# Expert choice: two steps of the dense network per tested bit, three tiles' outputs kept out of PSUM, transposes placed later in TensorE's order

## What was changed

Each tested bit is followed by two steps instead of one (`STEPS`). The outputs of tiles 0, 1 and 2 (`KEPT`) are copied by ScalarE into one of two `u` buffers, and VectorE weighs them from there. Tiles 0 to 3 are unrolled on every engine. TensorE's `turn` of tiles 0, 1 and 2 comes after expert 3 and expert 7 of tile 2 and after expert 2 of tile 3; the others stay after expert 1. `back` of tiles 0, 1 and 2 comes after expert 6 of tile 2 and after experts 1 and 6 of tile 3; the others come after expert 5. ScalarE's `store` moves with them, and GpSimd's input splits run further ahead of the `root` calls.

```diff
     E, F, CAP = 8, 512, 1024
     FC = F // P
     BITS = 30
+    KEPT = 3
+    STEPS = 2
     with ExitStack() as ctx:
         m = Mem(nc, ctx)
         wr = m.sb("wr", [P, E])
...
         off = m.sb("off", [P, 1])
         wb = [m.sb(f"wb{i}", [P, E, TOK]) for i in range(2)]
         hb = [m.sb(f"hb{i}", [P, FC, TOK]) for i in range(2)]
-        u = m.sb("e_u", [P, E, TOK])
+        u = [m.sb(f"e_u{i}", [P, E, TOK]) for i in range(2)]
         part = [m.sb(f"part{i}", [P, TOK]) for i in range(2)]
         acc = m.sb("acc", [P, TOK])
         st = m.sb("est", [P, SUB, 6])
...
         def drive(eng, unit, tail):
-            for T in range(2):
+            for T in range(4):
                 unit(T, T > 0)
-            with eng.Fori(2, TILES) as T:
+            with eng.Fori(4, TILES) as T:
                 unit(T, True)
             tail(TILES - 1)
...
                 pool.wait_ge(s["w_high"], e + 1)
                 nc.gpsimd.tensor_tensor(w1l[:, e, :], wb[0][:, e, :], w1h[:, e, :], ALU.subtract
                                         ).then_inc(s["w_split"], 1)
-            split_x(1, 1)
+            for T in range(1, 4):
+                split_x(T, T % 2)
             root(0)
-            split_x(2, 0)
+            split_x(4, 0)
             root(1)
-            with pool.Fori(1, TILES // 2 - 1) as q:
-                for i in range(2):
-                    split_x(2 * q + 1 + i, 1 - i)
-                    root(2 * q + i)
-            split_x(TILES - 1, 1)
+            root(2)
+            for T in range(5, TILES):
+                split_x(T, T % 2)
+                root(T - 2)
             root(TILES - 2)
             root(TILES - 1)
...
                 pe.wait_ge(s["gelu_done"], FC * g + f + 1)
                 if f == 0:
-                    if not isinstance(g, int) or g >= E + 2:
+                    if not isinstance(g, int) or g >= KEPT * E + 2:
                         pe.wait_ge(s["part_ready"], g - 1)
                     elif g >= 2:
                         pe.wait_ge(s["u_ready"], g - 1)
...
             def early(step):
-                e, f = step // FC, step % FC
-                hid(0, e, e, 0, f)
-                if e == 1 and f == 0:
+                g, f = step // FC, step % FC
+                hid(g // E, g, g % E, g // E, f)
+                if g == 1 and f == 0:
                     pe.wait_ge(s["w2_loaded"], 16)
-                if e >= 1:
-                    out(e - 1, e - 1, (e - 1) % 2, f)
+                if g >= 1:
+                    out(g - 1, (g - 1) % E, (g - 1) % 2, f)
             for i in range(BITS + 1):
                 pe.wait_ge(s["counted"], i + 1)
                 nc.tensor.matmul(PT[:, 0:1], same[:, :], cnt[:, :], start=True, stop=True).then_inc(s["bit_sent"], 1)
-                if i < BITS:
-                    early(i)
+                for step in range(STEPS * i, STEPS * i + (STEPS if i < BITS else 1)):
+                    early(step)
             pe.wait_ge(s["counted"], BITS + 2)
             nc.tensor.matmul(PB[:, 0:1], before[:, :], cum[:, L - 1:L], start=True, stop=True
                              ).then_inc(s["bit_sent"], 1)
-            for step in range(BITS, E * FC):
+            for step in range(STEPS * BITS + 1, 2 * E * FC):
                 early(step)
             def turn(T):
...
                     mm = nc.tensor.transpose(PB[:, j * P:(j + 1) * P], ln[:, j, :], ident[:, :])
                 mm.then_inc(s["x_turned"], 1)
-            def unit(T, ti, has_prev):
+            def unit(T, ti, turns, backs):
                 for e in range(E):
                     g = T * E + e
                     for f in range(FC):
                         hid(T, g, e, ti, f)
                     for f in range(FC):
                         out(g - 1, (e - 1) % E, (e + 1) % 2, f)
-                    if has_prev and e == 1:
-                        turn(T - 1)
-                    if has_prev and e == 4:
-                        back(T - 1)
+                    if e in backs:
+                        back(T - backs[e])
+                    if e in turns:
+                        turn(T - turns[e])
             def tail(T):
                 for f in range(FC):
...
                 turn(T)
                 back(T)
-            unit(1, 1, True)
-            with pe.Fori(1, TILES // 2) as q:
+            unit(2, 0, {3: 2, 7: 1}, {6: 2})
+            unit(3, 1, {2: 1}, {1: 2, 6: 1})
+            with pe.Fori(2, TILES // 2) as q:
                 for i in range(2):
-                    unit(2 * q + i, i, True)
+                    unit(2 * q + i, i, {1: 1}, {5: 1})
             tail(TILES - 1)
         @block.scalar
...
                 act.wait_ge(s["bit_sent"], BITS + 2)
                 nc.scalar.activation(off[:, :], PB[:, 0:1], ACT.Copy).then_inc(s["off_ready"], 1)
-            def keep_out(e):
-                act.wait_ge(s["out_done"], e + 1)
-                nc.scalar.activation(u[:, e, :], PO[e % 2][:, :], ACT.Identity, bias=b2[:, e:e + 1]
+            def keep_out(g):
+                e = g % E
+                act.wait_ge(s["out_done"], g + 1)
+                if g >= 2 * E:
+                    act.wait_ge(s["part_ready"], g - 2 * E + 1)
+                nc.scalar.activation(u[g // E % 2][:, e, :], PO[e % 2][:, :], ACT.Identity, bias=b2[:, e:e + 1]
                                      ).then_inc(s["u_ready"], 1)
             def gelu(g, e, i):
                 for f in range(FC):
-                    if isinstance(g, int) and g * FC + f == BITS:
+                    if isinstance(g, int) and g * FC + f == STEPS * BITS + 1:
                         offsets()
                     act.wait_ge(s["hid_done"], FC * g + f + 1)
                     if f == 0 and (not isinstance(g, int) or g >= 2):
...
             def unit(T, has_prev):
                 for e in range(E):
                     gelu(T * E + e, e, e % 2)
-                    if isinstance(T, int) and 1 <= T * E + e <= E:
+                    if isinstance(T, int) and 1 <= T * E + e <= KEPT * E:
                         keep_out(T * E + e - 1)
-                    if has_prev and e == 4:
-                        store(T - 1)
+                    if isinstance(T, int) and T == 3 and e == 2:
+                        store(1)
+                    if not (isinstance(T, int) and T < 2) and e == 7:
+                        store(T - (2 if isinstance(T, int) and T == 2 else 1))
             drive(act, unit, store)
...
             dve.wait_ge(s["biases_loaded"], 32)
             def weigh(T, g, e, i, ti):
-                early = isinstance(g, int) and g < E
+                early = isinstance(g, int) and g < KEPT * E
                 dve.wait_ge(s["u_ready" if early else "out_done"], g + 1)
                 if e == 0:
                     dve.wait_ge(s[f"wb_loaded{ti}"], 16 * T_half[0])
...
                 if e == 0 and (not isinstance(T, int) or T >= 1):
                     dve.wait_ge(s["acc_turned"], T)
                 if early:
-                    ins = nc.vector.tensor_tensor(dst[:, :], u[:, e, :], wb[ti][:, e, :], ALU.mult)
+                    ins = nc.vector.tensor_tensor(dst[:, :], u[ti][:, e, :], wb[ti][:, e, :], ALU.mult)
                 else:
                     ins = nc.vector.scalar_tensor_tensor(out=dst[:, :], in0=PO[i][:, :], scalar=b2[:, e:e + 1],
                                                          in1=wb[ti][:, e, :], op0=ALU.add, op1=ALU.mult)
...
                     if has_prev and e == 3:
                         apply(T - 1)
-            unit(0, 0, False)
-            unit(1, 1, True)
-            with dve.Fori(1, TILES // 2) as q:
+            for T in range(4):
+                unit(T, T % 2, T > 0)
+            with dve.Fori(2, TILES // 2) as q:
                 for i in range(2):
                     T_half[0] = q + 1
                     unit(2 * q + i, i, True)
```

## What the kernel has to compute

```python
B, L, D = 16, 256, 128; E, F, CAP = 8, 512, 1024
x_flat = layernorm(h).reshape(4096, 128)
probs = softmax(x_flat @ Wr, axis=0)             # per expert over all 4096 tokens
vals, idx = top_k(probs.T, 1024)                 # each expert takes 1024 tokens
hid = gelu(einsum('ecd,edf->ecf', x_flat[idx], W1) + b1, approximate=False)
out_e = einsum('ecf,efd->ecd', hid, W2) + b2
h = h + zeros.at[idx].add(vals * out_e)
```

## Where the time went without the edit

| what | value |
|---|---|
| median of 3 runs (lowest, highest) | 3593.43 us (3588.49, 3608.21) |
| the profiled execution: time, span | 3621.24 us, 3619.4 us |
| TensorE clock granted, mean over the span | 0.947 |
| busy over the span | PE 86%, DVE 67%, ACT 49%, POOL 50% |
| stretch 1838 to 1903 us (search): PE busy of 65 us, clock | 63.63 us, 0.89 |
| stretch 1903 to 1919 us: PE busy of 16 us, clock | 15.57 us, 1.00 |
| stretch 1919 to 1933 us: PE busy of 14 us, clock | 1.42 us, 0.70 |
| stretch 1933 to 2307 us: PE busy of 374 us, clock | 355.46 us, 0.97 |
| PE waits in this stage for `eln` (normalized tile), 8 times | 23.3 us in total |
| `wb<-token_weights`, 2048 KB, issue to landing | 13.8 us |

### One profiled run, no edit

One profiled execution on the slowest core, in us unless ns is written; L12 is line 12 of the kernel. 1 busy time (PEld: TensorE's weight loads), 2 busy tenths in 40 slices (PEclk: granted clock), 3 DMA queues, 4 the chain that ended last, 5 costly groups with the idle time before them and its releaser, 6 DMA issues. The chain is left out here.

```text
span 3619.4 us, 43054 instructions
## 1 busy us (share of the span) xinstructions
PE 3115.2 (86%) x11767; PEld 1847.6 (51%) x11767; DVE 2420.8 (67%) x4127; ACT 1782.1 (49%) x3119; POOL 1805.7 (50%) x1418
## 2 busy tenths in 40 slices
PE   8788888278888888798688999799999779999999
PEld 3334344123333333333255555477777657777777
DVE  1588887569999999999833222356665486666665
ACT  0245555166656657566223444355555434544454
POOL 0588887247776777777620000032332235555555
PEclk9999999579999999999879999899999989999999
DMA  1000000011111111111014111143333120000000
GB/s 29 0 5 9 5 9 0 28 59 70 59 70 60 69 58 70 66 62 71 35 49 84 35 46 23 55 148 123 113 135 137 59 65 4 4 4 5 4 4 7
DMA packets 69510, 175.45 MB, mean 48 GB/s; under 512 B 5673, under 2 KB 43434, under 8 KB 56706
## 3 DMA queue, kind: packets, MB, share of 16 engines
q1 hardware_dynamic: 69378, 173.84, 14.7%
HBM read 137.51 MB, written 36.31 MB: 48 GB/s over the span
## 5 line engine op out<-in xcount | busy, mean ns | idle before, releaser
L774 POOL TENSOR_TENSOR hc<-hs,Cs 128x1024 f32<-128x1024 f32 x256 | 602.7, 2358 | 236.3 <-DVE hs L1190 227.7
L1190 DVE TENSOR_TENSOR_SCAN hs<-dA,dbx 128x1024 f32<-128x1024 f32 x256 | 584.1, 2282 | 19.3 <-DVE dbx L1184 2.9
L2302 POOL TENSOR_TENSOR x_hl<-x_hf,x_hh 128x512 fp32r<-128x512 f32 x272 | 351.3, 1292 | 357.8 <-ACT x_hh L2441 357.2
L1087 ACT ACTIVATE dA<-dl,negA 128x510 f32<-128x510 f32 x512 | 339.9, 712 | 376.1 <-DVE hs L1190 317.0
L895 PE MATMUL PY<-hc,ident 128*128 128x512 f32 x1024 | 509.1, 621 | 13.6 <-POOL hc L774 13.5
L2549 DVE TENSOR_TENSOR x_hx<-x_s,xP 128x512 f32<-128x512 f32 x256 | 175.7, 686 | 220.7 <-PE xP L2362 168.2
L1184 DVE TENSOR_TENSOR dbx<-du,dbx 128x1024 f32<-128x1024 f32 x256 | 308.9, 1207 | 12.3 <-PE dbx L887 7.4
L2434 ACT ACTIVATE x_s<-xP 128x512 f32<-128x512 f32 x272 | 162.2, 596 | 291.5 <-PE xP L2353 290.8
L895 PEld LDWEIGHTS PY<-hc,ident 128*128 128x128 f32 x1024 | 200.2, 197 | 192.1 <-issue 139.1
L1548 ACT ACTIVATE hb<-ePH,e_b 128x512 f32<-128x512 f32 x256 | 175.4, 688 | 224.1 <-PE ePH L1442 223.4
L887 PE MATMUL dbx<-rows,pick 96*128 96x512 bf16 x512 | 161.0, 397 | 137.2 <-DVE hs L1190 136.8
(11 more groups left out here) (307 smaller groups left out, 7339.9 us busy)
## 6 DMA issues: line engine op xcount, KB each, us to landing
Cs<-state_outputs SPq DMA_DIRECT2D x64, 1024.0 KB, 4.7
head_dots<-dots SPq DMA_DIRECT2D x32, 1024.0 KB, 4.4
by_head<-head_dots SPq DMA_DIRECT2D x32, 1024.0 KB, 4.8
wb<-token_weights SPq DMA_DIRECT2D x8, 2048.0 KB, 13.8
x_raw<-in_x_w SPq DMA_DIRECT2D x24, 272.0 KB, 2.9
w<-in_tok_w SPq DMA_DIRECT2D x16, 192.0 KB, 2.5
wb<-in_e_w SPq DMA_DIRECT2D x1, 2048.0 KB, 7.7
e_w<-in_e_w SPq DMA_DIRECT2D x1, 2048.0 KB, 12.1
```

The lines of the kernel that those rows point to most:

```text
L774: nc.gpsimd.tensor_tensor(hc[n % NHC][:, :, :], hs[n % NHS][:, :, :], Cs[k % 2][:, n % CG:n % CG + 1, :].to_broadcast([P, CH, TOK]), ALU.m ...
L1087: ins = nc.scalar.activation(dst[:, :, lo:lo + L - 1], src[:, :, lo:lo + L - 1], ACT.Exp, scale=negA[:, d, c, n:n + 1])
L1190: nc.vector.tensor_tensor_scan(order(d, hs[n % NHS][:, :, :]), order(d, dA[d][n % NDA][:, :, :]), order(d, dbx[n % 2][:, :, :]), 0.0, ALU. ...
L2302: nc.gpsimd.tensor_tensor(hl[c % 2][:, :], hf[c % 2][:, :], hh[c % 2][:, :], ALU.subtract).then_inc(s["hidden_split"], 1)
```

## Expected

TensorE was taken to bound the stage; savings of 14 (weights gap), 31 (`back`) and 6 us (search) make 51, less 2 for small waits: 3593 - 49 = 3544 us, range 3532 to 3560.

## On the chip

Change in run time: -1.4%.

The kernel after takes 3546.62 us (median of 4 runs, 3532.89 to 3567.69) against 3591.47 us before (4 runs): the ratio is 0.986, with a 95% interval of 0.981 to 0.991. That is 45 us between the medians. The profiled execution took 3567.69 us and its span is 3565.9 us, 53.5 us shorter than the span before.

What follows compares the result with a forecast made beforehand.

Steps and rivals of the forecast that it cites:

- The back-transposes: `back` on TensorE waits for VectorE's norm: outputs 11.06 us apart instead of 6.17, 4.5 us lost in seven tiles, 31 us.
- The gap at the weights: TensorE's outputs 20.76 us apart while PSUM is full until weight DMA and VectorE's tile 0; 14 us, nearly all back.
- The 2 us set aside for small waits: Deduction from the 51 us sum for small waits in tiles 2 and 3, leaving 49 us.
- The search: Bits of 2.06 us set by VectorE's chain; two steps give TensorE's pace, saving 0.2 us times 30, 6 us.
- The way to the other side: Three-tile backlog makes copies and turns wait on VectorE; TensorE stops, slow clock follows, about 3605 us; slower given 0.02.

## Looking back

### Why the prediction was right, and which terms were off

The forecast was 3544 us with a range of 3532 to 3560 us; the median is 3546.62 us. The main cause of the gain is that TensorE, which bounds this stage, no longer waits in it. From the first bit's matmul to the last output matmul the stage fell from 468.5 to 412.0 us, by 56.5 us, and TensorE's waits for VectorE's normalized tile and for its finished sum of a tile went from 37.5 us to 6.5 us, all of it behind the last output matmul. The gain has three parts, each of which was changed and timed by itself.

- The back-transposes (forecast: each stalls TensorE 2.6 us for VectorE's normalization and then runs it at half clock, 4.5 us each, 31 us for seven). Moved one expert later in the old kernel, with only ScalarE's copy of their result moved along, the stage lost 28.4 us and the waits for the norm vanished; put back early for four tiles of the new kernel, they cost 17.0 us of the 18.0 us by which the stage grew. So this is the largest part, half of the gain. The mechanism held; the size was 9% too large, mostly because the figure was read from one back-transpose and taken seven times. Six of the seven cost 4.2 to 4.5 us over the 6.6 us without a wait; one cost 2.8 us, as the granted clock stayed at 1.00 behind it.
- The gap at the weights (forecast: 14 us, nearly all back, no new stall from VectorE's backlog). Two tiles kept out of PSUM and tile 0's transposes placed later, with one step per bit, took 17.9 us off the stage; the outputs around the gap came 6.62 us apart instead of 20.76, which is 14.1 us. The forecast put the gap down to full output buffers. The profile before shows TensorE stopped at tile 0's transposes instead (12.58 us for VectorE's sum), and by the order of the code the buffers would have stopped it one expert later; keeping tiles and moving the transposes were never timed apart. The schedule came out as worked out: VectorE began 19.8 us after the last bit's matmul, one copy of ScalarE waited 4.0 us for it without stopping TensorE, and it was through tile 2 at 2009.9 us, 4.5 us ahead of that tile's transposes. The 2 us set aside for small waits were not needed.
- The search (forecast: 0.2 us per bit, 6 us). This is the step that was mis-sized. With one step of the dense network per bit in the new kernel the stage grew by 12.7 us, twice the forecast. A bit with one step takes 2.055 us and one with two takes 3.33 us, while a step elsewhere takes 1.555 us, so 2.055 + 1.555 - 3.33 = 0.28 us are saved per bit, 8.4 us for thirty. The other 4 us come at the start, and the forecast did not think of them. With one step per bit TensorE waited a little at each of the first five bits and stayed at half clock for over 11 us, which cost 3.1 us; with two it had the full clock after 4 us. And with two the first two bits, whose four steps have no output matmul yet, saved 1.4 us against later ones, which one step per bit does not give, as VectorE's chain sets the time there.

The three parts sum to 28.4 + 14.1 + 12.7 = 55.2 us of the 56.5. Of the rest, 1.1 us is that the gap at the weights was that much longer in the kernel with only the back-transposes moved. The reordering on GpSimd was not timed by itself; these figures leave it less than 1 us. The forecast of 49 us was 7.5 us too small for the stage. Its total still came within 3 us of the median, because the medians moved only 45 us: single executions vary by some 30 us, in the profiles through the first stage, and the four executions of each kernel seem to have hit its early and late ends in different shares. The lower two of the four (3532.89 and 3533.09 us) lie 55.5 us below the median of the lower group of the kernel before (3588.5 us, 20 of 31 executions), as the stage's stretch would have it. The closeness of the total is therefore partly chance: two of the four single times lie above the upper end of the range.

The way to the other side, in which the backlog of three tiles makes copies and the tiles' transposes wait for VectorE until TensorE stops, did not occur. VectorE needed 14.1 us for each of the tiles 1 and 2 and TensorE about 50 per tile, so VectorE waited for TensorE's transposes (11.58 and 5.30 us) and not the reverse.

How much each part of the change was needed: one step per bit and three kept tiles, with all transposes late, already gives 3544.75 us by its median of 10, which the medians do not tell apart from the whole change. The lower groups do: nine of its ten executions (3541.47 to 3549.76 us) have a median 11.6 us above the two lower executions of the whole change, and by the stage's stretch the second step is worth 12.7 us. Whether the third kept tile is needed with two steps was not run.

By the Trainium skill, page "TensorE: Matmul & The Clock Gate", section "What's actually happening", the gate knows two levels, 1.2 and 2.4 GHz, and the window in which it looks at activity runs freely and does not start with the kernel. The traces agree with the first: the granted clock of the search reads 0.50 or 1.00 but for the microsecond of the change, and hidden matmuls start 0.43 us apart at the low level and 0.23 us at the high one. The second would explain why equal waits of 2.6 us cost the clock in six cases and not in the seventh; no run here shows the window itself.

### What to carry to other kernels

An in-order engine that bounds a stage should meet a result of another engine only well after it is ready. Here one expert of distance (6 us) turned seven waits of 2.6 us into none, and the half clock behind six of them went too. Price such a wait by the distance between the same operations before and behind it, over several occurrences, and compare it with a stretch without one. Where small work of a bounding engine alternates with a serial chain on another, filling the chain's whole period can also bring the full clock sooner: here after 4 and 7 us in two profiles, against 13 to 15 us in four.

### What the runs showed of the hardware

A wait of TensorE of 2.6 us can cost 4.4 us or 2.8 us. The wait is the same, but in six of seven cases matmuls behind it ran slow for about 3 us (granted clock 0.50, hidden matmuls starting 0.43 us apart instead of 0.23), and in one they did not (granted clock 1.00).

In the first stage TensorE is busy nearly throughout (25.2 of the 28 us from 12 us on, then 34.9 of 35), yet its embedding matmuls, in batches of 14, stay at half pace for tens of microseconds, and for how long differs between executions of kernels whose first stage is the same. In the profiles before and after a batch took 12.15 us at 55 us and at 110 us still; in that of the kernel with only the back-transposes moved the switch fell at about 55 us:

```profile
40.89 12.15 PE L228 MATMUL PC<-xin,ew 80*128 80x512 f32 x14
...
54.73 6.71 PE L228 MATMUL PC<-xin,ew 80*128 80x512 f32 x14
...
62.71 6.18 PE L228 MATMUL PC<-xin,ew 80*128 80x512 f32 x14
```

Against it, the kernel before:

```profile
54.88 12.15 PE L228 MATMUL PC<-xin,ew 80*128 80x512 f32 x14
...
110.24 12.15 PE L228 MATMUL PC<-xin,ew 80*128 80x512 f32 x14
```

The granted clock reads 1.00 for 12 to 75 us in both, although the batches from 62 to 75 us differ in length by two. The recorded clock does not tell the two apart there, and the length of the matmuls does; that it is the clock which halves their pace is not shown. With the late switch the stages behind start up to 32 us later, more than half of what the change brings. What sets the moment of the switch stays open.
